# Cross-attention and a feed-forward layer: the fp16 pieces of q and k turned by DMA transposes instead of TensorE

### What does this kernel compute?

```
# x, ctx: (64, 64, 128) float32; 16 heads of 8
def block(x, c):                                  # attention
    h = layernorm(x)
    q = heads(h @ Wq.T + bq);  k, v = heads(c @ Wkv.T + bkv)
    q, k = rms_norm(q) * q_gamma, rms_norm(k) * k_gamma
    x = x + softmax(q @ k.T / sqrt(8)) @ v
    h = layernorm(x)                              # feed-forward, 128 -> 512 -> 128
    h = round(h @ w1 + b1, 2**-8)
    h = round(piecewise_linear_gelu(h), 2**-8)    # 33 breakpoints on [-4, 4]
    return x + round(h @ w2 + b2, 2**-8)
```

### What does the change do?

The pieces of a step are no longer turned by TensorE. SyncE issues two DMA transposes per step, one for q and one for k, each from 128 x 1024 fp16 of `parts` to 128 x 8 x 128 of `partsT`; both tiles exist twice now. The scores of a step, its exponentials and what follows move one step later in every engine's order. On GpSimd the two `pow` instructions of a step (first and second layer norm) become one over four columns, and the second norm's statistics run later. The step loops, plain Python ones before and after, are written in one piece.

```diff
+        parts = [sb(f"parts{k}", [P, 2 * K_BASE + 32], F16) for k in range(2)]
+        def side(buf, which):
+            return parts[buf][:, K_BASE * which:K_BASE * which + SIDE]
-        partsT = [sb(f"partsT{t}", [P, 2, KT, P], F16) for t in range(2)]
+        partsT = [sb(f"partsT{buf}", [P, 2, 2, KT, P], F16) for buf in range(2)]
...
         def _(sp):
+            def turn_parts(s):
+                sp.wait_ge(S["hi_ready"], s + 1)
+                sp.wait_ge(S["shift_ready"], s + 1)
+                sp.wait_ge(S["lo_ready"], s + 1)
+                wait(sp, "scores_ready", 4 * (s - 1))
+                for which in range(2):
+                    sp.dma_start_transpose(partsT[s % 2][:, which, :, :, :].rearrange("p t k n -> p (t k) n"),
+                                           side(s % 2, which)).then_inc(S[f"parts_t{s % 2}"], 16)
...
-            for j in range(1, STEPS // 2 - 1):
-                load_c(2 * j, 0)
-                load_x(2 * j + 2)
-                load_c(2 * j + 1, 1)
-                load_x(2 * j + 3)
+            for s in range(STEPS):
+                if runs(s + 2, STEPS):
+                    load_c(s + 2, s % 2)
+                if runs(s + 4, STEPS):
+                    load_x(s + 4)
+                turn_parts(s)
...
         def _(pool):
+            def norms(i):
+                first, second = runs(i + 2, STEPS), runs(i - 4, STEPS)
+                cols = slice(0 if first else 2, 4 if second else 2)
+                st, rs = stats[i % 2], rstd[i % 2]
...
+                g.tensor_tensor(rs[:, cols], var_eps[:, cols], minus_half[:, cols], ALU.pow).then_inc(S["ln_rstd"], 1)
...
             def lows(s):
                 wait(pool, "hi_ready", s + 1)
-                wait(pool, "parts_t", 2 * s)
+                wait(pool, f"parts_t{s % 2}", 32 * (s // 2))
...
+            def step(i):
+                norms(i)
+                if runs(i + 1, STEPS):
+                    lows(i + 1)
+                if runs(i - 2, STEPS):
+                    residual(i - 2)
...
         def _(act):
-            def copy_parts(s):
-                wait(act, "parts_t", 2 * s + 1)
-                wait(act, "scores_ready", 4 * s)
-                a.activation(partsT[0][:].rearrange("p q k n -> p (q k n)"), bank_qkT, ACT.Copy).then_inc(S["parts_t_copied0"], 1)
...
             def step(s):
                 if runs(s + 1, STEPS):
                     square(s + 1)
-                if runs(s, STEPS):
-                    copy_parts(s)
-                if runs(s + 1, STEPS):
                     rms(s + 1)
-                if runs(s - 1, STEPS):
-                    copy_outT(s - 1)
+                if runs(s - 2, STEPS):
+                    copy_outT(s - 2)
                 if runs(s + 2, STEPS):
                     copy_in(s + 2)
-                if runs(s, STEPS):
+                if runs(s - 1, STEPS):
                     for i in range(4):
-                        exps(s, i)
+                        exps(s - 1, i)
...
         def _(dve):
             def highs(s):
...
-                wait(dve, "parts_t", 2 * s)
+                wait(dve, f"parts_t{s % 2}", 32 * (s // 2))
...
-            def copy_parts(s):
-                wait(dve, "parts_t", 2 * s + 2)
-                wait(dve, "scores_ready", 4 * s)
-                v.tensor_copy(partsT[1][:].rearrange("p q k n -> p (q k n)"), bank_qkT).then_inc(S["parts_t_copied1"], 1)
...
             def step(s, par):
                 if runs(s + 1, STEPS):
                     mean_square(s + 1)
-                if runs(s - 2, STEPS):
-                    ln2_statistics(s - 2)
+                if runs(s - 3, STEPS):
+                    ln2_statistics(s - 3)
                 if runs(s + 1, STEPS):
                     bias_v(s + 1, (par + 1) % 4)
-                if runs(s, STEPS):
-                    copy_parts(s)
-                if runs(s + 1, STEPS):
                     normalise(s + 1)
                     highs(s + 1)
-                if runs(s - 1, STEPS):
-                    heads_out(s - 1)
                 if runs(s - 2, STEPS):
-                    norm_x2(s - 2)
+                    heads_out(s - 2)
+                if runs(s - 4, STEPS):
+                    norm_x2(s - 4)
                 if runs(s + 3, STEPS):
                     ln_statistics(s + 3)
...
         def _(pe):
-            def transpose_parts(s, t):
...
             def scores(s, t):
-                wait(pe, ("parts_t_copied0", "parts_t_copied1")[t], s + 1)
+                wait(pe, f"parts_t{s % 2}", 32 * (s // 2 + 1))
...
             def step(s, par):
-                if runs(s, STEPS):
-                    transpose_parts(s, 0)
-                if runs(s - 1, STEPS):
-                    times_v(s - 1, 0, (par + 3) % 4)
+                if runs(s - 2, STEPS):
+                    times_v(s - 2, 0, (par + 2) % 4)
                 if runs(s + 1, STEPS):
                     project_v(s + 1)
-                if runs(s, STEPS):
-                    transpose_parts(s, 1)
+                if runs(s - 2, STEPS):
+                    times_v(s - 2, 1, (par + 2) % 4)
                 if runs(s - 1, STEPS):
-                    times_v(s - 1, 1, (par + 3) % 4)
-                if runs(s, STEPS):
-                    scores(s, 0)
+                    scores(s - 1, 0)
                 if runs(s + 2, STEPS):
                     transpose_in(s + 2, par % 2)
-                if runs(s, STEPS):
-                    scores(s, 1)
                 if runs(s - 1, STEPS):
-                    out_back(s - 1)
+                    scores(s - 1, 1)
+                if runs(s - 2, STEPS):
+                    out_back(s - 2)
                 if runs(s + 2, STEPS):
                     project_qk(s + 2)
...
-            transpose_parts(last_step, 0)
+            step(last_step, last_step % 4)
             transpose_x2(1)
-            times_v(last_step - 1, 0, (last_step - 1) % 4)
-            transpose_parts(last_step, 1)
-            times_v(last_step - 1, 1, (last_step - 1) % 4)
-            scores(last_step, 0)
-            scores(last_step, 1)
+            for t in range(2):
+                times_v(last_step - 1, t, (last_step - 1) % 4)
+            for t in range(2):
+                scores(last_step, t)
```

More of the change, by code:

```diff
@@ L95, in xattn_ffn @@
         pick16 = sb("pick16", [P, P], F16)
-        ln_eps = sb("ln_eps", [P, 2])
-        minus_half = sb("minus_half", [P, 2])
+        minus_half = sb("minus_half", [P, 4])
         rms_eps = sb("rms_eps", [P, 1])
@@ L125, in xattn_ffn @@
         c_in = [sb(f"c_in{k}", [P, 2, DIM]) for k in range(2)]
-        stats = sb("stats", [P, 2, 3])
+        stats = [sb(f"stats{k}", [P, 4, 3]) for k in range(2)]
         stats_guard = sb("stats_guard", [P, 6])
         moments = sb("moments", [P, 1, 2])
[L130 to L134, removed]
+        var_eps = sb("var_eps", [P, 4])
+        rstd = [sb(f"rstd{k}", [P, 4]) for k in range(2)]
         xn2_all = sb("xn2_all", [P, TOKENS])
@@ L142, in xattn_ffn, with slot, both @@
         qk_hat = sb("qk_hat", [P, 2, 2, DIM])
[L145 to L154, removed]
+        parts = [sb(f"parts{k}", [P, 2 * K_BASE + 32], F16) for k in range(2)]
+        def side(buf, which):
+            return parts[buf][:, K_BASE * which:K_BASE * which + SIDE]
+        def slot(buf, which, n):
+            return side(buf, which).rearrange("p (g s d) -> p g s d", s=4, d=DH)[:, :, n, :]
+        def both(buf, offset, stride):
+            return parts[buf][:, offset:offset + 2 * stride].rearrange("p (w r) -> p w r", w=2)[:, :, 0:SIDE].rearrange(
                 "p w (g s d) -> p w g s d", s=4, d=DH)
-        high_slots = both(0, K_BASE + DH)[:, :, :, 0:2, :]
-        low_slot = both(2 * DH, K_BASE - 2 * DH)[:, :, :, 0, :]
-        partsT = [sb(f"partsT{t}", [P, 2, KT, P], F16) for t in range(2)]
+        high_slots = [both(buf, 0, K_BASE + DH)[:, :, :, 0:2, :] for buf in range(2)]
+        low_slot = [both(buf, 2 * DH, K_BASE - 2 * DH)[:, :, :, 0, :] for buf in range(2)]
+        partsT = [sb(f"partsT{buf}", [P, 2, 2, KT, P], F16) for buf in range(2)]
         probs = [sb(f"probs{i}", [P, 2, 2, P]) for i in range(4)]
@@ L199, in xattn_ffn @@
             in_t in_t_copied qk_proj qk_squared ms_ready ms_logged rms_ready qk_normed
-            hi_ready shift_ready lo_ready parts_t parts_t_copied0 parts_t_copied1 scores_ready probs_ready v_proj v_evac
+            hi_ready shift_ready lo_ready parts_t0 parts_t1 scores_ready probs_ready v_proj v_evac
             pv_done outT_copied out_back den_ready attn_ready x1_ready
@@ L203, in xattn_ffn @@
             g_qk g_squared g_ms g_logged g_rms g_normed  g_high g_parts_t g_parts_copied g_scores g_max
-            ln2_stats ln2_var ln2_rstd xn2_ready x2_t x2_t_copied h_first hz_first h_proj hz_ready
+            ln2_stats xn2_ready x2_t x2_t_copied h_first hz_first h_proj hz_ready
             seg_ready frac_ready glo_ready ghi_ready rise_ready slope_done gelu0_done gelu1_done actq0_ready actq1_ready
```

(157 more changed lines are left out.)

3 lines of the change are left out of this document (removed).

### What did one profiled run look like?

The page is one execution under the profiler, slowest core; times in us unless marked ns, Lnnn a source line. Parts: engine busy times, 40 slices in busy tenths (PEclk is TensorE's granted clock), DMA queues, the critical chain, the costliest instruction groups (busy, mean ns, idle before and its releaser), DMA issues.

```text
span 217.1 us, 8020 instructions
## 1 busy us (share of the span) xinstructions
PE 184.1 (85%) x3308; PEld 143.5 (66%) x3308; DVE 189.3 (87%) x348; ACT 146.3 (67%) x226; POOL 117.9 (54%) x166
## 2 busy tenths in 40 slices
PE   1172889999999999999999789959799999986693
PEld 0161768888888888888888645456566566654592
DVE  6628968799999999999999757999999999999992
ACT  2021367778977778987777778867487878878511
POOL 7330864687677687767675501465165444655430
PEclk9996699999999999999999999988999999999679
DMA  4270111011211011100000000000101011010103
GB/s 110 82 206 10 51 53 49 14 44 51 54 53 49 27 32 53 51 27 29 8 3 3 3 3 2 3 0 0 48 5 48 0 48 51 0 48 0 48 0 97
DMA packets 14835, 7.95 MB, mean 37 GB/s; under 512 B 1072, under 2 KB 14576, under 8 KB 14800
## 3 DMA queue, kind: packets, MB, share of 16 engines
q1 hardware_dynamic: 14272, 7.20, 11.6%
q10 hardware_dynamic: 528, 0.25, 0.4%
HBM read 5.35 MB, written 2.10 MB: 34 GB/s over the span
## 4 chain that ended last, share of the span: by engine, by line
PE 44%; DVE 23%; issue 13%; POOL 13%; DMA 2%; ACT 1%; SPq 1%; DVEq 0%; POOLq 0%; ACTq 0%
POOL y_raw L406 8%; PE bank_o L1022 8%; PE banks_p L992 7%; PE banks_p L964 5%; PE banks_s L1006 5%; DVE frac L835 4%; DVE banks_p L842 4%; PE banks_p L974 4%; PE bank_o L1032 4%; PE banks_p L960 3%; DMA bkv_rep<-in_L_xattn_bkv_dram 2%; DVE y_raw L850 2%; DVE act_q L856 2%; PE banks_p L943 2%; DVE seg L829 2%
## 5 line engine op out<-in xcount | busy, mean ns | idle before, releaser
L406 POOL TENSOR_TENSOR y_raw<-g_lo,y_raw 128x1024 f32<-128x1024 f32 x15 | 35.4, 2363 | 36.4 <-DVE frac L835 35.4
L1144 PEld LDWEIGHTS bank_o<-w,act_q 128*128 128x128 f32 x224 | 29.9, 211 | 6.6 <-DVE act_q L856 5.9
L460 ACT ACTIVATE probs<-banks_s 128x512 f32<-128x512 f32 x64 | 33.0, 610 | 1.2 <-PE banks_s L1006 1.1
L334 POOL TENSOR_TENSOR parts<-qk_hat,parts 128x512 f16<-128x512 f32 x16 | 18.6, 1160 | 26.6 <-DVE parts L635 26.6
L1144 PE MATMUL bank_o<-w,act_q 128*128 128x128 f32 x224 | 31.4, 299 | 1.5 <-DVE act_q L856 1.3
L1129 PE MATMUL banks_s<-x2T,w 128*128 128x512 f32 x60 | 31.2, 602 | 0.0
L521 ACT ACTIVATE g_lo<-seg,gelu_lo 128x1024 f32<-128x1024 f32 x16 | 18.4, 1150 | 9.1 <-DVE seg L829 9.1
L530 ACT ACTIVATE banks_p<-seg,gelu_hi 128x1024 f32<-128x1024 f32 x16 | 17.9, 1118 | 8.8 <-DVE y_raw L850 8.8
L992 PE MATMUL banks_p<-ident,parts 128*128 128x128 f16 x256 | 19.6, 219 | 1.8 <-POOL parts L334 1.6
L1022 PE MATMUL bank_o<-probs,v_blk 128*32 128x64 f32 x1024 | 20.7, 222 | 0.0
L611 DVE TENSOR_SCALAR xn_all<-x_all,stats,rstd 128x128 f32<-128x128 f32 x32 | 20.1, 667 | 0.0
(11 more groups left out here) (114 smaller groups left out, 427.4 us busy)
## 6 DMA issues: line engine op xcount, KB each, us to landing
x_all<-in_x_dram SPq DMA_DIRECT2D x16, 128.0 KB, 2.9
c_in<-in_ctx_dram SPq DMA_DIRECT2D x16, 128.0 KB, 2.4
out_dram<-x_all SPq DMA_DIRECT2D x7, 256.0 KB, 2.3
w<-in_L_ffn_w_dram SPq DMA_DIRECT2D x2, 256.0 KB, 3.2
out_dram<-x_all SPq DMA_DIRECT2D x2, 128.0 KB, 1.9
b_rows<-in_L_ffn_b_dram SPq DMA_DIRECT2D x1, 192.0 KB, 3.6
wkv_raw<-in_L_xattn_Wkv_dram ACTq DMA_DIRECT2D x1, 128.0 KB, 2.9
bkv_rep<-in_L_xattn_bkv_dram SPq DMA_DIRECT2D x1, 128.0 KB, 5.4
```

The lines of the kernel that those rows point to most:

```text
L334: g.tensor_tensor(low_slot, qk_hat[:].rearrange("p w t (h d) -> p w (t h) d", d=DH), high_slots[:, :, :, 0, :], ALU.subtract).then_inc(S[" ...
L406: g.tensor_tensor(y_raw[u][:], g_lo[n % 3][:], y_raw[u][:], ALU.add).then_inc(S[f"gelu{u}_done"], 1)
L460: a.activation(probs[i][:].rearrange("p t g n -> p (t g n)"), bank_s(i), ACT.Exp).then_inc(S["probs_ready"], 1)
L1144: last = t_.matmul(out, act_q[u][:, c, P * t:P * t + P], w2[:, CH // UNITS * u + c, :], start=False, stop=(u == UNITS - 1 and t == GT - 1 ...
```

### What were the times without the change?

| | before |
|---|---|
| time, median of 3 runs | 219.82 us (218.77 to 220.97) |
| span of the profiled execution (its own time is not given apart) | 217.1 us |
| busy: PE / VectorE / ScalarE / GpSimd | 184.1 / 189.3 / 146.3 / 117.9 us |
| busy from 45 to 130 us (attention steps): PE / VectorE / ScalarE / GpSimd | 82.36 / 77.85 / 67.95 / 55.95 us |
| granted TensorE clock there | 1.00 |
| transposes of the pieces (L992), 256 matmuls | 19.6 us busy |

### What did the forecast say?

The prediction took TensorE to bound the steps from 45 to 130 us, with VectorE close behind. It summed 219.8 - 11.5 (steps) + 2.5 (hand-over) to about 211 us, range 203 to 234.

### Did it help?

The kernel now needs 2.3% more time.

The changed kernel takes 224.96 us (median of 4 runs, 223.51 to 225.48) against 219.84 us before: ratio 1.0228, 95% interval 1.0173 to 1.0284. It is slower.

The account below looks back on a forecast made before the run.

Parts of the forecast that it names:

- Shorter steps: Steps from 45 to 130 us: without both transpose batches and their copies, 11 to 12 us gained over some 15 steps.
- The price of a step's delay: Hand-over to the feed-forward part: with later scores the last step drains with less work beside it, costing 2 to 3 us.
- Bound by TensorE: Steps of about 6.3 us from 45 to 130 us: the chain of waits runs on PE without a gap, VectorE following closely.
- the 0.75 forecast: Each step: 1.03 us of PE transposes removed, of which 0.75 us was taken as kept, since TensorE and VectorE feed each other tightly.
- merging GpSimd's two powers is not on the path: GpSimd, in the steps: the merge of the powers was said not to be on the path; no size given.
- the transposes would fit: Each step's two 256 KB transfers: the turn may take 7.5 us, a pair per 5.5 us period; overlapped it fits.
- The way to a slower kernel that was named: Every step waits for a 7.5 us transfer pair: 1.2 us more on 16 steps, about 241 us; slower by over 1%: 0.38.

### Why was the prediction wrong?

The kernel became 2.3% slower (224.96 against 219.84 us), where 211 us was forecast. The forecast put two terms on the time before, and both failed, by about 7 us each. Shorter steps were to give 11 to 12 us; in the profiled executions the last normalise of q and k came only 4.0 us earlier. The scores that now run a step later were to cost 2 to 3 us at the hand-over from attention to feed-forward; from the last normalise to the first instruction of the feed-forward part it takes 20.8 us and took 11.3, so they cost 9.4. The hand-over is the main cause of a slower kernel: its 9.4 us outweigh the 4.0.

- **The price of a step's delay, put at 2 to 3 us, came out at 9.4.** It was sized as one more round with less work beside it. It is a round whose parts wait for one another: scores wait for free score banks, the exponentials for the probabilities' buffer, the next product with v for the division of the heads before it, through one PSUM bank. With the scores a step later but TensorE still turning the pieces, the kernel took 222.42 us (ratio 1.0116, 1.0047 to 1.0185) and the hand-over 16.4 us: 5.0 of the 9.4 us come with the delay alone. With only the last scores put ahead of the product with v before them, the feed-forward part began 1.9 us earlier and the kernel took 222.15 us.
- **The rest of the 9.4 us was in no sentence of the prediction.** TensorE stopped three times inside groups of scores, 2.28, 1.14 and 1.34 us, 4.76 in all, against 2.17 us of such stops with the delay alone: 2.6 us. It was waiting for its instructions: each stop ended 1.4 to 1.5 us after a fetch of 16 KB of them. Its granted clock, 1.00 from 108 to 115 us, was 0.76 from 115 to 118, where the first stop lies, and 0.54 from 118 to 135 us, and there the product with v took 1.94 us for 64 matmuls instead of 1.10. With three matmuls added in its waits the clock was 0.90 there, the two products took 1.10 us each, 1.7 us less, and the kernel took 221.21 us. 5.0 + 2.6 + 1.7 is 9.3 us, but each of the three rests on single traces. With GpSimd's power split again and nothing added, the profiled execution had a clock of 0.90 at the hand-over too, and a hand-over of 16.4 us.
- **"Bound by TensorE" was true and not enough.** 1.03 us of transposes did leave TensorE's chain in each step, but the quiet step fell from 6.40 to 6.12 us, not by the 0.75 forecast. A second loop was nearly as long: division of the heads, second norm and statistics of the next x (VectorE), centre, power and scale (GpSimd), transposes of x, scores and transposes back (TensorE). Before the change it could already be read: GpSimd finished the scaled x at 73.76 us and TensorE began to turn it at 74.00:

```profile
73.15 0.61 POOL L315 TENSOR_TENSOR xn<-xn,rstd 128x256 f32<-128x256 f32 x1
...
74.00 0.25 PEld L948 LDWEIGHTS banks_p<-ident,xn 128*128 128x128 f32 x2
```

Taking the statistics ahead of the division opened the loop, and quiet steps fell to 5.77 us.
- **That merging GpSimd's two powers is not on the path was wrong.** The merge put 1.02 us into that loop where 0.70 stood. With two powers again quiet steps were 5.80 us, 0.60 less than before the change and so most of the 0.75 forecast; of the total, four runs from 216.45 to 222.94 us, no more can be said. So the change removed from one loop and added to the next.
- **That the transposes would fit was right.** They landed 4.4 us after issue, where 9.95 us were available, and quiet steps were 6.11 us with transfers of 32 bytes in their place. The way to a slower kernel that was named, each step waiting for the transfers, did not happen; that the range, which reached to 234 us, held the measured time is luck. What they did cost was indirect: with those small transfers the kernel took 220.38 us (ratio 1.0047, 0.9996 to 1.0098, against 1.0228), so most of the 2.3% went with them. But the hand-over still took 18.4 us, 7.1 more than before, and no gain was left.

Still open: how much of the stops comes from the transfers. Without them three stops remained, 3.56 us. The fetches there took 0.94 to 0.96 us each, and 1.28 to 1.71 in the changed kernel; but before the change, with no such transfers, they ranged from 0.88 to 1.41 us too. The fetches were not varied by themselves. Open too is how much of the clock's recovery is due to the added matmuls.

### What carries over to other kernels?

Before taking work from the engine that the chain of waits names, look for the next loop: where one engine's result arrives 0.2 us before the busy engine takes it, little of the gain may be left. A step of delay in a pipeline is paid once, at its end, and by most of a round (here 5.0 of 6.4 us, before the stops and the clock added theirs); count that round from the waits between its stages, not from the engines' busy time. And an urgent instruction that is merged with one that is not urgent takes the other's work into its loop.

### What did the runs show of the hardware?

TensorE's stops at the hand-over stand where its instructions run out. They come 127 and 126 matmuls apart, each with a weight load: between the first and the second 9 scores, 4 transposes back, 4 of x, 64 products and 46 scores. In the timeline of TensorE after:

```profile
117.56 0.42 PE L967 MATMUL banks_s<-partsT 32*64 32x64 f16 x9 [2.28 <-issue]
...
117.91 1.11 PE L993 MATMUL bank_o<-ident,outT 128*128 128x128 f32 x4
...
118.82 1.06 PE L1065 MATMUL banks_p<-ident,xn_all 128*128 128x128 f32 x4
...
120.03 1.94 PE L983 MATMUL bank_o<-probs,v_blk 128*32 128x64 f32 x64
...
121.89 0.89 PE L967 MATMUL banks_s<-partsT 32*64 32x64 f16 x46
...
123.92 0.47 PE L967 MATMUL banks_s<-partsT 32*64 32x64 f16 x18 [1.14 <-issue]
```

That is 254 instructions, and 252 to the third stop. The page of the kernel after has the queue that fetches instructions (packets, MB, share of 16 engines):

```profile
q8 instruction: 24, 0.39, 0.8%
```

These are 24 packets of 16 KB. By the packets in its trace, three of them ended at 116.16, 122.54 and 128.83 us, and TensorE went on at 117.56, 123.92 and 130.29, 1.4 to 1.5 us behind each. In the profiles of the kernel before and of all the experiments too, each stop of the hand-over ended 1.2 to 1.5 us behind such a packet. So these stops were waits for instructions.

The Trainium skill, page "Runtime: NRT & Kernel Launch", section "Instruction fetch mechanics", says that instructions come in blocks of 16 KiB, 256 of them, and that crossing a block is mostly hidden. The spacing agrees with the first; the second does not hold here, where the stops were 1.14 to 2.28 us, in a stretch of many small matmuls. In the steps from 45 to 113 us the longest such stop was 1.08 us.

The transposes are slower than the plain transfers of this kernel. Before, their queue had 7.20 MB in 11.6% of 217.1 us on the 16 engines, 25 us, so 286 GB/s:

```profile
q1 hardware_dynamic: 14272, 7.20, 11.6%
```

The transposes added 8.40 MB and raised the share to 40.1% of 222.8 us, 64 us more by the time of its packets, so 131 GB/s. The Trainium skill, page "DMA: Bandwidth & Descriptors", section "Latency and other measured facts", has 261 GB/s for a DMA transpose with a strided middle dimension; here it was half of that.
